# Flags of sorted rows rewritten in halves, a normalisation's power moved among row scatters, and three result scatters moved

## The chip, the cores and the metric

The kernel runs on one core of one Trainium2 chip. A core has five engines with queues of their own, each of which takes its instructions in order: TensorE (PE) for matmuls and transposes, VectorE (DVE), ScalarE (ACT), GpSimd (POOL), and SyncE (SP), which here only issues DMAs. DMAs issued by SP and the indirect DMAs issued by POOL move data between memory (HBM) and the on-chip memory. Engines wait for each other, and for DMAs, through semaphores. The metric is the time of one execution in microseconds (us) on the device, as the median of several runs.

## The reference

Four layers follow each other on an input of 8 x 256 tokens with 128 features, each with a layer normalisation in front and a residual addition behind it:

- a gated recurrent attention with 16 heads (convolutions, L2 norms, a recurrence over 256 steps),
- a linear layer with the signs of a weight,
- a causal attention over all sequences with 16 query heads and 4 key/value heads,
- a mixture of 8 experts, of which each token uses 2.

The last layer is where the change lies:

```python
logits = jnp.einsum('td,ed->te', xt, Wr)
scores = softmax(logits)
k_scores, k_ids = top_k(scores, 2)
k_w = k_scores / (k_scores.sum(-1) + eps)
g = jnp.einsum('td,efd->etf', xt, Wg)
u = jnp.einsum('td,efd->etf', xt, Wu)
out_e = jnp.einsum('etf,edf->etd', relu(g) * u, Wd)
out = sum over the two experts of k_w * out_e
x = x + out
```

(`eps` is that of the type; the shapes are 128 features and 512 hidden units per expert.)

## The kernel before

**Sorted experts.** The 2048 tokens are taken in two sets, S = 0 and 1, of 1024 tokens each. For each set DVE computes the two experts of each token and the place of each of the 2048 token copies in an order sorted by expert (`route`; the places lie in `POS`). POOL then writes the normalised tokens row by row into that order with sixteen indirect DMAs of 128 rows each into a buffer `xs` in HBM (`scat`, lines 2024 to 2039): scatter m takes block h = m % 8 of the tokens, for their first expert (k = 0, m below 8) or their second (k = 1). A row has 130 floats: 128 features, the number of the token, and in column 129 a flag, 0 for the first expert and 1024 for the second. Both are taken from the same tile `XE[S]` (named `et` for set 0 and `qb` for set 1), so column 129 has to be rewritten between the first eight scatters and the second eight, and only when the first eight have read it. In the kernel before, a memset of all eight blocks (L2036) waits for the landing of the first eight scatters, counted by a semaphore `l_sc[S]`.

**Tiles.** 23 tiles of 128 sorted rows are worked off per set, i = 0 to 45. For each tile SP loads the rows (`load`, L571, into `kc`) and the expert's weights of 768 KB (`wgt`, L581, into `AM` or `V`); PE transposes the rows (`T`, L1061), then computes two products for the hidden layer (`G` and `U`, L1069) and the output (`Y`, L1076); ACT evicts the transposed rows (L1393), applies relu (L1399) and evicts the result into one of six buffers `YB` (L1405); DVE multiplies (L1865) and computes where each row's result goes from columns 128 and 129 (`place`, L1849); POOL scatters the result into `ys` (`back`, L2044). A buffer `YB` is written again, and the indices of a result are, only when the `back` of six tiles earlier has landed. All loads of rows of a set wait until all sixteen scatters of the set have landed (line 564). At the end the two results of each token are read back and added (L1873).

**Order.** All engines walk the same list of ticks and in each tick issue their own part of its items, in the order in which the items were entered. `TB = (53, 76)`: tile i of set 0 runs at tick 53 + i, set 1 begins at tick 76; the transpose of a tile is one tick ahead, and its `Y` one behind. In ticks 43 to 52 the third layer's attention is still running (PE: L977 to L1034; exponentials on ACT: L1381). The third normalisation of the last layer (tokens 1024 to 1535, `("ex", 2)`) is entered at ticks 47 to 49: DVE's statistics at tick 47 (up to L1492), the power -0.5 on POOL at tick 47 (L1955), the scaling on DVE at tick 48 (L1504), four transposes on PE at tick 49 (L632). At one tick, the normalisations are entered ahead of the scatters, and the scatters ahead of the `back`s. Scatters of set 0 stand at ticks 43 to 46 (four each) and those of set 1 at ticks 67 to 72 (three each):

```python
for m in range(16):
    t = b + 5 + m // (3 if S else 4)
    at_tick(t, ("scat", S, m, t))
```

so in POOL's queue the power comes behind scatter 15 of set 0. A `back` is usually entered at the tick of its `Y`; those of tiles 13 to 18 are entered later, tile 13 at tick 70 and tiles 14 to 18 at tick 73 (line 353), which puts them behind scatters of set 1: tile 13's behind scatter 11 and the others behind scatter 15.

Of the kernel before, what the change touches and what calls it, by code (L numbers as in the profile page):

```python
# [22 lines left out]
NS = 23  # L23
# [10 lines left out]
def program(nc, x_d, wqkv_d, conv_d, wab_d, gate_d, wo_d, sgn_d, lay2_d, wex_d,  # L34
            ident_d, bmask_d, emask_d, lmask_d, sel_d, reset_d, out_d):
    with ExitStack() as ctx:  # L36
# [3 lines left out]
        def sem(name):  # L40
            return ctx.enter_context(nc.semaphore(name))
# [106 lines left out]
        XE = [a.rearrange("p (t n) -> p t n", t=8) for a in (etf, qbf)]  # L148
# [25 lines left out]
        l_aw, l_zero, l_rep = sem("l_aw"), sem("l_zero"), [sem(f"l_rep{q}") for q in range(NP)]  # L174
# [31 lines left out]
        s_one = sem("s_one")  # L206
# [7 lines left out]
        l_sc, l_xs, l_w, l_ys, l_g = (sem("l_sc0"), sem("l_sc1")), [sem(f"l_xs{k}") for k in range(NX)], [sem(f"l_w{k}") for k in range(6)], [  # L214
            sem(f"l_ys{k}") for k in range(6)], [sem(f"l_g{k}") for k in range(2)]
# [70 lines left out]
        TILE = [TB[i // NS] + i % NS for i in range(NTL)]  # L286
# [11 lines left out]
        def at_tick(t, *items):  # L298
            SIDE.setdefault(t, []).extend(items)
# [25 lines left out]
        for p in range(NP):  # L325
            b = 12 * p + 23
# [4 lines left out]
        for S in range(2):  # L331
            b = 12 * (2 * S + 1) + 26
            at_tick(b, ("route", S, 0))
            at_tick(b + 1, ("rexp", S), ("route", S, 1))
            at_tick(b + 2, ("route", S, 2))
            at_tick(b + 3, ("route", S, 3))
            at_tick(b + 4, ("rank", S), ("route", S, 4), ("route", S, 5))
            at_tick(b + 5, ("route", S, 6))
            at_tick(b + 6, ("route", S, 7))
            for m in range(16):  # L340
                t = b + 5 + m // (3 if S else 4)
                at_tick(t, ("scat", S, m, t))
        for i in range(NTL):
            at_tick(TILE[i] - 1, ("T", i))
# [5 lines left out]
            at_tick(TILE[i], ("U", i))  # L350
        for i in range(NTL):
            at_tick(TILE[i], ("place", i))
            at_tick({67: 70, 68: 73, 69: 73, 70: 73, 71: 73, 72: 73}.get(TILE[i] + 1, TILE[i] + 1), ("back", i))
            at_tick(max(TILE[i] - 6, TB[i // NS] - 2), ("load", i))
            at_tick(TILE[i - 6] + 2 if i >= 6 else TB[0] - 8 + i, ("wgt", i))
        for t in range(NT):
            b = TB[1] + 3 + 2 * t if t < 8 else TILE[-1] + 2
# [45 lines left out]
        def nth(ch, q, x):  # L403
            return 4 * q + 2 * ch + x
# [31 lines left out]
        def _(e):  # L436
# [116 lines left out]
            def item(kind, *a):  # L553
                if kind == "rep":
                    replicate(*a)
                elif kind == "turn":
                    ch, q, x = a
                    e.wait_ge(s_cq, nth(*a) + 1)
                    for gp in range(2):
                        r0 = 64 * gp + 48  # L560
                        e.dma_start(QT[q][r0:r0 + 3, x, :, 256 * ch:256 * ch + 256], MXT[ch][x][12 * gp:12 * gp + 12, :]).then_inc(l_mx, 16)
                elif kind == "load":
                    i, = a
                    e.wait_ge(l_sc[i // NS], 256)
                    if i >= NX:
                        e.wait_ge(s_et, i - NX + 1)
                        e.wait_ge(s_place, i - NX + 1)
                    else:
                        e.wait_ge(l_rep[3], 16 * len(REP))
                        e.wait_ge(s_p3, 2 * NP)  # L570
                    e.dma_start(XSR[i % NX], xs_d[i // NS][128 * (i % NS):128 * (i % NS) + 128, :]).then_inc(l_xs[i % NX], 16)  # L571
                elif kind == "wgt":
                    i, = a
                    e.wait_ge(s_ix2, 2 * (i // NS) + 2)
                    if i >= 6:
                        e.wait_ge(s_y, i - 5)
                    else:
                        e.wait_ge(s_x, 8 * NN)
                    row = nc.values_load(IW[i // NS][0:1, i % NS:i % NS + 1], engines=[mybir.EngineType.SP], min_val=0, max_val=896,
                                         skip_runtime_bounds_check_because="the index is 128 times a count of at most 7")  # L580
                    e.dma_start(WR[i % 6], wex_d[bass.ds(row, 128), :]).then_inc(l_w[i % 6], 16)  # L581
                elif kind == "res":
                    u, = a
                    S, half = u // 2, u % 2
                    for k in range(NY):
                        e.wait_ge(l_ys[k], 16 * len([i for i in range(NS * (S + 1)) if i % NY == k]))  # L586
                    if S:
                        e.wait_ge(s_xo, 8 * half + 8)  # L588
                    for k in range(2):
                        r = 1024 * k + 512 * half  # L590
                        e.dma_start(GB[half][:, :, k, :], ys_d[S][r:r + 512, :].rearrange("(t p) n -> p t n", p=128)).then_inc(l_g[half], 16)  # L591
                elif kind == "out":
                    t, = a
                    e.wait_ge(s_xo, 2 * t + 2)
                    e.dma_start(out_d[t // 2, (t % 2) * 128:(t % 2) * 128 + 128, :], X[:, t, :]).then_inc(s_out, 16)
# [18 lines left out]
            for t in range(NTICK):  # L614
                for it in tick(t):
                    item(*it)
# [1330 lines left out]
        def _(e):  # L1947
            def norm(key):
                i = NI[key]
                _, _, _, w, _ = NORMS[i]  # L1950
                rs = st[:, i % 2, 32:40].rearrange("p (k w) -> p k w", k=4)
                e.wait_ge(s_nvar, i + 1)
                if i:
                    e.wait_ge(s_nrs, i)
                e.tensor_tensor(rs[:, 0:w, 0], rs[:, 0:w, 0], nh[:, 0:w], ALU.pow).then_inc(s_nrs, 1)  # L1955
# [52 lines left out]
            def item(kind, *a):  # L2008
                if kind == "QQ":
                    q, = a  # L2010
                    e.wait_ge(s_p2, 2 * q + 1)
                    if q:
                        e.wait_ge(l_rep[q - 1], 16 * len(REP))
                    e.tensor_tensor(Q3, Qy, Q2, ALU.subtract).then_inc(s_p3, 1)
                elif kind == "KK":
                    q, = a
                    e.wait_ge(s_p2, 2 * q + 2)
                    if q == 0:
                        e.wait_ge(l_zero, 32)
                    e.tensor_tensor(K3, Ky[q], K2, ALU.subtract).then_inc(s_p3, 1)  # L2020
                elif kind == "stats":
                    norm(*a)
                elif kind == "scat":
                    S, m, t = a
                    h, k = m % 8, m // 8
                    e.wait_ge(s_ix2, 2 * S + 1)
                    if S:
                        e.wait_ge(s_et, t - TB[0] + 1)
                    else:
                        e.wait_ge(s_un[1], t - 6)  # L2030
                    if h == 0:
                        if k == 0:
                            e.wait_ge(l_zero, 32)
                        else:
                            e.wait_ge(l_sc[S], 128)
                        e.memset(XE[S][:, :, 129], 1024.0 * k).then_inc(s_one, 1)  # L2036
                        e.wait_ge(s_one, 2 * S + k + 4)
                    e.indirect_dma_start(xs_d[S], bass.IndirectOffsetOnAxis(ap=POS[S][:, k, h:h + 1], axis=0), XE[S][:, h, :],
                                         None).then_inc(l_sc[S], 16)
                elif kind == "back":  # L2040
                    i, = a
                    e.wait_ge(s_ye, i + 1)
                    e.wait_ge(s_place, i + 1)  # L2043
                    e.indirect_dma_start(ys_d[i // NS], bass.IndirectOffsetOnAxis(ap=IDX[i % NX], axis=0), YB[i % NY], None).then_inc(  # L2044
                        l_ys[i % NY], 16)
# [7 lines left out]
            for s in range(LAG, NN + LAG + 3):  # L2053
# [14 lines left out]
                if s == 38: item("QQ", 0)  # L2068
                if s == 39: item("KK", 0)
# [15 lines left out]
                for k in range(10):  # L2085
                    for t in MORE.get((s, k), []):
                        for it in tick(t):
                            item(*it)
# [89 lines left out]
```

## Time and profile before

| | us |
|---|---|
| median of 3 runs | 1263.94 |
| lowest and highest | 1261.47, 1265.97 |
| the profiled execution | 1270.19 |
| its span (first to last instruction) | 1268.6 |
| PE busy in it | 1110.3 |
| DVE busy | 912.0 |
| ACT busy | 796.8 |
| POOL busy | 608.3 |

The profile is one execution. Its times start at the first instruction. Busy times of PE are those of overlapping matmuls, so a busy engine need not be at its peak. The mean granted TensorE clock was 0.94 of full speed (2.4 GHz); the low level is half of that (1.2 GHz, shown as 0.50). What an idle stretch waited for is inferred from semaphores; where a wait has several conditions, the row names only the one that the profile takes as last.

### The profile page before, as it was taken

To read this page: it belongs to the slowest core of one execution; us is meant where nothing else is said; L and a number is where in the kernel's file an instruction comes from. 1 tells how busy PE (TensorE), PEld (TensorE's weight loads), DVE (VectorE), ACT (ScalarE), POOL (GpSimd) and SP (SyncE) were. 2 spreads that over 40 slices of the span, in tenths; PEclk is the share of its full clock that TensorE was granted. 3 is DMA by queue.
4 is the path that set the end of the run, shared out by engine and by line. 5 is a ranking of instruction groups with operands and counts; after the bars stand their busy time and mean duration, and the time that the engine had idled before them with its cause. 6 is when DMAs were issued, how large, how long until landed. Compare 5 with 4: busy or idle time off the path is not lost. (4 is left out here: it accounts for less than half of the span.)

```text
span 1268.6 us, 37004 instructions
## 1 busy us (share of the span) xinstructions
PE 1110.3 (88%) x14528; PEld 800.2 (63%) x14528; DVE 912.0 (72%) x1866; ACT 796.8 (63%) x1467; POOL 608.3 (48%) x1231
## 2 busy tenths in 40 slices
PE   5768899999999999999988989986879878698895
PEld 1113576776676776677677777775545444598895
DVE  5866789998899998899976787884457566143233
ACT  4756888888988888998865776753334333233331
POOL 2334366667566667567656655654010103234532
PEclk9888899999999999999988999997689888699998
DMA  9312222221222222222213222412001103278794
GB/s 205 45 44 68 56 71 54 56 73 53 54 73 53 53 58 71 50 61 61 60 43 89 54 56 70 71 33 31 8 14 22 29 8 123 80 251 308 251 343 155
DMA packets 129852, 106.45 MB, mean 84 GB/s; under 512 B 59872, under 2 KB 117344, under 8 KB 129424
## 3 DMA queue, kind: packets, MB, share of 16 engines
q1 hardware_dynamic: 127184, 98.94, 29.0%
q0 software_dynamic: 2496, 5.15, 1.1%
q8 instruction: 116, 1.90, 0.6%
q14 instruction: 56, 0.46, 0.1%
HBM read 87.17 MB, written 15.81 MB: 81 GB/s over the span
## 5 line engine op out<-in xcount | busy, mean ns | idle before, releaser
L1983 POOL TENSOR_TENSOR SU<-SU 128x14 f32<-128x14 f32 (+6 forms) x448 | 154.6, 345 | 35.1
L1979 POOL TENSOR_TENSOR SU<-SU 128x14 f32<-128x14 f32 (+6 forms) x448 | 152.3, 340 | 34.9
L1516 DVE SCALAR_TENSOR_TENSOR vc<-vy,conv,vc 128x512 f32<-128x512 f32 x192 | 152.3, 793 | 14.3 <-ACT vc L1211 13.9
L1516 DVE SCALAR_TENSOR_TENSOR kc<-ky,conv,kc 128x512 f32<-128x512 f32 x162 | 127.2, 811 | 9.9 <-ACT kc L1185 8.9
L2060 POOL TENSOR_TENSOR RR<-RR,nh 128x8 f32<-128x8 f32 x32 | 65.1, 2035 | 137.6 <-DVE RR L1658 137.5
L749 PE MATMUL pair<-SM,KQ 64*128 64x128 f32 (+1 forms) x512 | 75.3, 371 | 16.8 <-DVE AM L1586 13.4
L1865 DVE TENSOR_TENSOR vy<-bank,vc 128x512 f32<-128x512 f32 x46 | 31.8, 692 | 79.3 <-issue 51.5
L713 PE MATMUL pair<-xnT,WQ 128*128 128x512 f32 x128 | 73.8, 659 | 0.2 <-DVE SM L1535 0.2
L681 PE MATMUL pair<-xnT,WQ 128*128 128x512 f32 x128 | 70.9, 638 | 1.5 <-ACT xnT L1173 0.8
L1069 PE MATMUL bank<-YF,AM 128*128 128x128 f32 x512 | 68.9, 282 | 0.0
L1819 DVE TENSOR_REDUCE SM<-pair 128x4 f32<-128x1024 f32 x32 | 39.1, 1221 | 40.2 <-PE pair L981 40.0
L1069 PEld LDWEIGHTS bank<-YF,AM 128*128 128x128 f32 x512 | 64.8, 199 | 0.0
L749 PE MATMUL pair<-KQ 64*128 64x128 f32 (+1 forms) x512 | 64.6, 329 | 0.0
L1302 ACT ACTIVATE qb<-pair 128x512 f32<-128x512 f32 x29 | 17.3, 597 | 70.0 <-PE pair L869 70.0
L1955 POOL TENSOR_TENSOR st<-st,nh 128x4 f32<-128x4 f32 x16 | 18.9, 1184 | 84.7 <-DVE st L1492 75.8
L749 PEld LDWEIGHTS pair<-SM,KQ 64*128 64x128 f32 x512 | 39.5, 189 | 27.9 <-DVE AM L1586 19.4
L1973 POOL MEMSET SU<- 128x16 f32 x32 | 4.1, 127 | 103.3 <-DMA SU<-scratch 103.3
L2044 POOL DMA_INDIRECT ys<-YF,PP x24 | 23.3, 971 | 63.0 <-ACT YF L1405 61.5
L1586 DVE TENSOR_TENSOR AM<-pair,SM 128x512 f32<-128x512 f32 x76 | 48.7, 681 | 6.7 <-ACT SM L1263 5.0
L724 PE MATMUL pair<-ident,vc 128*128 128x128 f32 x256 | 41.0, 284 | 12.8 <-ACT vc L1215 12.8
L1206 ACT ACTIVATE vy<-pair 128x512 f32<-128x512 f32 x64 | 38.2, 598 | 21.9 <-PE pair L713 20.6
L724 PEld LDWEIGHTS pair<-ident,vc 128*128 128x128 f32 x256 | 28.7, 143 | 33.5 <-issue 29.7
(323 smaller groups left out, 3246.2 us busy)
## 6 DMA issues: line engine op xcount, KB each, us to landing
AM<-in_wex_dram SPq DMA_DIRECT2D x32, 768.0 KB, 6.3
SM<-dscr SPq DMA_DIRECT2D x58, 256.0 KB, 3.9
V<-in_wex_dram SPq DMA_DIRECT2D x14, 768.0 KB
et<-dscr SPq DMA_DIRECT2D x38, 256.0 KB, 3.7
SM<-fscr SPq DMA_DIRECT2D x64, 128.0 KB, 3.0
scratch<-AM SPq DMA_DIRECT2D x128, 48.0 KB, 1.8
SU<-scratch SPq DMA_DIRECT2D x256, 15.5 KB
xs<-in_lay_dram SPq DMA_DIRECT2D x2, 1495.0 KB, 21.1
```

Of the source, the lines that this page charges most:

```text
L681: e.matmul(kbank(t)[:, :], wqkv[:, ct * 128:(ct + 1) * 128], xT[:, p % 3, :], start=True, stop=True).then_inc(s_kproj, 1)
L713: e.matmul(vbank(v)[:, :], wqkv[:, ct * 128:(ct + 1) * 128], xT[:, (n // NG) % 3, :], start=True, stop=True).then_inc(s_vproj, 1)
L724: ins = e.transpose(bank[0][:, k * 128:(k + 1) * 128], vc[:, hh, k * 128:(k + 1) * 128], ident[:, :])
L749: ins = e.matmul(bank[(3, 1)[hh]][:, part], KQ[hp:hp + 64, m, b, 0, s0:s0 + 128], moved, start=True, stop=True)
L1069: ins = e.matmul(bank[4 if kind == "G" else 6][:, jj * 128:(jj + 1) * 128], W[:, o + jj * 128:o + jj * 128 + 128], XST[i % 2], start=True, ...
L1206: e.activation(vy[:, v % 2, :, 3:259], vbank(v)[:, :].rearrange("p (b t) -> p b t", b=2), ACT.Copy).then_inc(s_vcopy, 1)
L1516: e.scalar_tensor_tensor(c, y[:, :, k:k + 256], conv[:, ct, k:k + 1], c, ALU.mult, ALU.add).then_inc(s_c, 1)
L1586: ins = e.tensor_tensor(AM[:, hh, part, :].rearrange("p (c n) -> p c n", c=3)[:, 0:3:2, :], G[:, :].rearrange("p (k t) -> p k t", k=2), E. ...
L1819: e.tensor_reduce(MX[ch][:, x, 1, :, 2 * u - 2:2 * u], D2[ch][:, :].rearrange("p (g m t) -> p g m t", g=2, m=2), AX.X, ALU.max).then_inc(s ...
L1979: e.tensor_tensor(tmp[:, 0:k, 0:15 - k], sub[:, 0:k, k:k + 1].to_broadcast([128, k, 15 - k]), sub[:, k:k + 1, k + 1:16].to_broadcast([128, ...
L1983: e.tensor_tensor(sub[:, 0:k, k + 1:16], sub[:, 0:k, k + 1:16], tmp[:, 0:k, 0:15 - k], ALU.subtract).then_inc(s_su, 1)
L2060: e.tensor_tensor(RR[:, 1, :, :], RR[:, 0, :, :], nh[:, :].rearrange("p (t h) -> p t h", t=4), ALU.pow).then_inc(s_r2, 1)
```

## The change

1. The scatters of set 0 stand at ticks 43 (0 to 3), 44 (4 to 7), 45 (8 and 9) and 47 (10 to 15). At tick 47 the power of the normalisation `("ex", 2)` is entered ahead of them, so it comes between scatters 9 and 10 on POOL.
2. The flag column is written in three memsets per set: 0 in all eight blocks ahead of scatter 0, 1024 in blocks 0 to 3 ahead of scatter 8 when scatters 0 to 3 have landed, and 1024 in blocks 4 to 7 ahead of scatter 12 when scatters 4 to 7 have landed. For that the semaphore counts by half of the blocks (`l_sc[h // 4]`), over both sets, and the loads of rows wait for both.
3. The results of tiles 13, 14 and 15 are scattered at ticks 68, 69 and 70: in POOL's queue behind scatters 5, 8 and 11 of set 1. Tiles 16 to 18 stay at tick 73.

```diff
@@ -338,7 +338,7 @@
             for m in range(16):
-                t = b + 5 + m // (3 if S else 4)
+                t = b + 5 + m // 3 if S else b + 5 + m // 4 if m < 10 else b + 9
                 at_tick(t, ("scat", S, m, t))
@@ -350,7 +350,7 @@
             at_tick(TILE[i], ("place", i))
-            at_tick({67: 70, 68: 73, 69: 73, 70: 73, 71: 73, 72: 73}.get(TILE[i] + 1, TILE[i] + 1), ("back", i))
+            at_tick({67: 68, 68: 69, 69: 70, 70: 73, 71: 73, 72: 73}.get(TILE[i] + 1, TILE[i] + 1), ("back", i))
@@ -561,7 +561,8 @@
                 elif kind == "load":
                     i, = a
-                    e.wait_ge(l_sc[i // NS], 256)
+                    e.wait_ge(l_sc[0], 128 * (i // NS) + 128)
+                    e.wait_ge(l_sc[1], 128 * (i // NS) + 128)
@@ -2028,15 +2029,20 @@
-                    if h == 0:
-                        if k == 0:
-                            e.wait_ge(l_zero, 32)
-                        else:
-                            e.wait_ge(l_sc[S], 128)
-                        e.memset(XE[S][:, :, 129], 1024.0 * k).then_inc(s_one, 1)
-                        e.wait_ge(s_one, 2 * S + k + 4)
+                    if m == 0:
+                        e.wait_ge(l_zero, 32)
+                        e.memset(XE[S][:, :, 129], 0.0).then_inc(s_one, 1)
+                        e.wait_ge(s_one, 3 * S + 4)
+                    if m == 8:
+                        e.wait_ge(l_sc[0], 128 * S + 64)
+                        e.memset(XE[S][:, 0:4, 129], 1024.0).then_inc(s_one, 1)
+                        e.wait_ge(s_one, 3 * S + 5)
+                    if m == 12:
+                        e.wait_ge(l_sc[1], 128 * S + 64)
+                        e.memset(XE[S][:, 4:8, 129], 1024.0).then_inc(s_one, 1)
+                        e.wait_ge(s_one, 3 * S + 6)
                     e.indirect_dma_start(xs_d[S], bass.IndirectOffsetOnAxis(ap=POS[S][:, k, h:h + 1], axis=0), XE[S][:, h, :],
-                                         None).then_inc(l_sc[S], 16)
+                                         None).then_inc(l_sc[h // 4], 16)
```

## Rows read from the trace of the kernel before

**Rows 1.** The page's first part: busy us, share, instructions of an engine

```profile
PE 1110.3 (88%) x14528; PEld 800.2 (63%) x14528; DVE 912.0 (72%) x1866; ACT 796.8 (63%) x1467; POOL 608.3 (48%) x1231
```

**Rows 2.** Chain of waits that ended last: start, us, what

```profile
1230.02 1.16 PE bank L1076 x8
```

**Rows 3.** Windows: length, busy us of PE, PEld, DVE, ACT, POOL, PEclk, DMA, GB/s

```profile
1076.00:1087.00 11.00, 0.36 (x2) 0.36 (x3) 1.20 (x5) 0.17 (x1) 7.58 (x8) 0.64 0.58 201
...
1169.00:1182.00 13.00, 4.29 (x26) 4.14 (x26) 1.48 (x4) 1.43 (x4) 9.95 (x11) 0.74 0.29 96
1182.00:1253.00 71.00, 69.85 (x599) 68.58 (x599) 24.72 (x65) 27.41 (x71) 27.59 (x29) 1.00 0.87 302
```

**Rows 4.** Timeline of POOL, set 0: start, us, instruction, idle time before and releaser

```profile
1063.00 0.96 POOL L2038 DMA_INDIRECT xs<-et,PP  x1 [0.30 <-PE pair L981]
...
1068.08 0.97 POOL L2038 DMA_INDIRECT xs<-et,PP  x1 [0.31 <-issue]
1073.81 0.11 POOL L2036 MEMSET et<- 128x8 f32 x1 [4.75 <-PE pair L990]
1074.47 0.97 POOL L2038 DMA_INDIRECT xs<-et,PP  x1 [0.56 <-POOL et L2036]
...
1083.38 0.97 POOL L2038 DMA_INDIRECT xs<-et,PP  x1 [0.30 <-issue]
1084.37 1.06 POOL L1955 TENSOR_TENSOR st<-st,nh 128x4 f32<-128x4 f32 x1
```

**Rows 5.** Timeline of DVE around the third normalisation

```profile
1071.75 0.17 DVE L1492 TENSOR_SCALAR st<-st 128x4 f32<-128x4 f32 x1
1085.47 1.11 DVE L1504 TENSOR_SCALAR qb<-X,st 128x128 f32<-128x128 f32 x4 [13.55 <-POOL st L1955]
```

**Rows 6.** Timeline of PE from the normalisation to the first transposed rows

```profile
1086.64 1.11 PE L632 MATMUL bank<-ident,qb 128*128 128x128 f32 x4 [10.88 <-DVE qb L1504]
...
1096.12 0.44 PE L1061 MATMUL bank<-ident,kc 128*128 128x128 f32 x1
1097.31 0.61 PE L990 MATMUL pair<-SM 51*128 51x512 bf16 x2 [0.75 <-ACT AM L1381]
```

**Rows 7.** Timeline of SP: weight loads (L581) and loads of rows (L571)

```profile
1067.93 2.14 SPq L581 DMA_DIRECT2D AM<-in_wex_dram  x3
...
1078.75 1.22 SPq L581 DMA_DIRECT2D V<-in_wex_dram  x2
1087.72 21.68 SPq L571 DMA_DIRECT2D kc<-xs  x8
...
1180.03 1.30 SPq L571 DMA_DIRECT2D kc<-xs  x3
```

**Rows 8.** Timeline of POOL, set 1

```profile
1160.21 0.97 POOL L2038 DMA_INDIRECT xs<-qb,PP  x1 [0.30 <-issue]
1166.86 0.11 POOL L2036 MEMSET qb<- 128x8 f32 x1 [5.67 <-DMA xs<-qb,PP]
...
1172.62 0.96 POOL L2044 DMA_INDIRECT ys<-YF,PP  x1 [0.30 <-issue]
...
1177.71 0.97 POOL L2038 DMA_INDIRECT xs<-qb,PP  x1 [0.30 <-issue]
```

**Rows 9.** Timeline of PE: transposes of tiles 22, 23 and 24

```profile
1175.36 0.45 PE L1061 MATMUL bank<-ident,kc 128*128 128x128 f32 x1 [6.47 <-ACT YF L1405]
...
1182.00 0.33 PE L1061 MATMUL bank<-ident,kc 128*128 128x128 f32 x1 [2.35 <-DMA kc<-xs]
...
1184.85 0.27 PE L1061 MATMUL bank<-ident,kc 128*128 128x128 f32 x1
```

**Rows 10.** POOL's row scatters (L2038), both sets: issue to landing

```profile
DMA to landing us min/median/max: 2.3/4.2/6.5
```

**Rows 11.** Windows, columns as in rows 3: PEclk behind both stops

```profile
1092.00:1094.00 2.00, 2.00 (x26) 1.43 (x18) 0.14 (x2) 0.00 (x0) 0.00 (x0) 0.80 0.00 0
...
1178.00:1179.00 1.00, 1.00 (x10) 1.00 (x10) 0.00 (x0) 0.16 (x1) 0.70 (x2) 0.94 0.17 50
```

## Prediction, written before the changed kernel was run

> **What bounds the kernel now.** I read the page first: TensorE (PE) is busy for 1110.3 of 1268.6 us [rows 1], so a change that touches only POOL's queue can gain only where PE stands still behind POOL. The chain of waits that ended last begins at 1230, in PE's expert matmuls, which follow each other up to the scatter of the last result and the final additions [rows 2]; nothing of the change lies there, so what it gains must be a shift of everything that comes later. The windows by stage find the two places where PE stands still: 0.36 us busy out of 11 between 1076 and 1087, and 4.29 out of 13 between 1169 and 1182, while from 1182 to 1253 it is busy for 69.85 of 71 us at full clock [rows 3]. Time saved ahead of either place is therefore carried to the end, unless something else is next in line there.
>
> *First stop.* POOL issues sixteen row scatters of set 0, about 1.27 us apart. Ahead of scatter 8 it stands for 4.75 us; the row names a PE instruction as releaser, but the flags' rewrite there waits for the landing of scatters 0 to 7, and the PE condition of scatter 8 was met long before. Behind scatter 15, at 1084.37, comes the power of the third normalisation [rows 4]. DVE had its input ready at 1071.92 and then waits 13.55 us for the result [rows 5]; PE waits 10.88 us for DVE, from 1075.76 to 1086.64 [rows 6]. The loads of sorted rows, which wait for all sixteen scatters, leave SP at 1087.72 [rows 7], but the first transpose of a sorted row comes only at 1096.12: there PE's own attention work is late, not the rows.
>
> *Second stop.* In set 1 scatter 7 is issued at 1160.21 and the rewrite waits 5.67 us for the landing; one result (back 13) stands between scatters 11 and 12 and scatter 15 starts at 1177.71 [rows 8]. PE stops for 6.47 us until ScalarE may evict into the buffer of back 13 (tile 22 starts at 1175.36), and again for 2.35 us until the first rows of set 1 are loaded (tile 23 at 1182.00) [rows 9]. The second wait ends last: tile 23 needs all sixteen scatters, whatever becomes of the results.
>
> **The change, part by part: set 0.** The rewrite is halved: scatter 8 needs only scatters 0 to 3 to have landed. Scatter 3 starts at 1063.00 [rows 4] and a scatter lands 2.3 to 6.5 us after its start, 4.2 in the middle [rows 10]: by 1069.5 at the latest, when scatter 7 has just ended (1069.05) and the memset is being issued. The wait of 4.75 us goes; at worst 0.2 us of it stays. A rewrite without a wait costs 0.30 us of gap, 0.11 for the memset and up to 0.56 behind it [rows 4]: 0.7 to 1.0 us. So scatter 8 starts near 1069.9, scatter 9 at 1071.2, and it ends at 1072.2. The power stands there now, ahead of scatters 10 to 15. Its input was ready at 1071.92 [rows 5], so POOL does not wait for it; it takes 1.06 us, to 1073.3. DVE needs 1.17 us more until PE can start [rows 5, 6]: 1074.5. PE is busy until 1075.76, so up to 1.2 us of error here is hidden, and PE's stop of 10.88 us goes whole. With the same durations as before the first transpose of sorted rows could then come at 1096.12 - 10.9 = 1085.3.
>
> What is late next is the rows. POOL goes on: scatters 10 and 11 from 1073.6, a second rewrite (scatters 4 to 7 had landed by 1073.81 [rows 4], so no wait), scatters 12 to 15; the last starts at 1073.6 + 5 x 1.27 + 0.7 = 1080.6, against 1083.38: 4.75 saved, 1.36 paid for the power with its gap, 0.7 for the memset. How long it takes to land is the open price. Before, SP's load left 4.34 us after that start [rows 4, 7]; scatter 7, among three weight loads issued from 1067.93, took 5.73; the bounds are 2.3 and 6.5 [rows 10]. Two weight loads issued from 1078.75 [rows 7] still run at this time (DMA share 0.58 between 1076 and 1087 [rows 3]) and the scatter now falls further into them, so I take 5.0: load at 1085.6. From a load's issue to the transpose it is 1.97 us where nothing else is late (1180.03 to 1182.00 [rows 7, 9]): 1087.6. This is later than 1085.3, so the load decides, and the shift is 1096.12 - 1087.6 = **8.5 us**; with 2.3 us PE decides and it is 10.8, with 6.5 it is 7.0. Between the first and the second transpose PE waits 0.75 us for an exponential [rows 6], which will be long done when the rows come: **0.8 us** more.
>
> **Set 1 and the three results.** The wait of 5.67 us goes for the same reason (scatter 3 has 7 us to land). Backs 13, 14 and 15 now stand ahead of scatters 6, 9 and 12; one of them was ahead of scatter 12 already, so two more are in front of scatter 15, 2 x 1.27 = 2.54 us, and one more rewrite, 0.7. Scatter 15 starts at 1177.71 - 5.67 + 2.54 + 0.7 = 1175.3, **2.4 us** earlier. Its landing I leave at 2.3 us (1177.71 to the load at 1180.03 [rows 7, 8]): as before, SP stands at the load of tile 23 and issues no weights behind it; at 6.5 us, as under traffic, the 2.4 turn into a loss of 1.8. The results themselves save nothing: buffers for tiles 19 to 21 are free in time, so PE goes through tile 22 at once, at 1168.9 where it stops now (1175.36 - 6.47), and 2.85 us later, as long as a tile takes (1182.00 to 1184.85 [rows 9]), stops at 1171.7 for tile 23, until 1179.6. Two stops with work between them become one of 8 us.
>
> That has a price of its own. After the stop of 10.88 us the granted clock was low (half) until about 1092.8, 6.2 us into the new work; after the one of 6.47 us until about 1178.1, 2.7 us in [rows 11]. After the 2.35 us stop it was full at once, and tile 23 ran at full clock [rows 3]. So before, the low clock fell on tile 22, which had time; now it falls on tile 23, which has none: half of 2.7 to 6.2 us is 1.4 to 3.1 us, and I take **2.2 us** of loss. The Trainium skill, page TensorE: Matmul & The Clock Gate, section HAM oscillation, says that a long wait for DMA between bursts of matmuls throttles the clock, so that the next burst starts cold. By it this change, which joins two waits into a longer one, pays at tile 23; by the row of the 2.35 us stop it would pay nothing and the sum would be 2.2 us better.
>
> Sum: 8.5 + 0.8 + 2.4 - 2.2 = **9.5 us**. The profiled execution took 1270.19 us (span 1268.6 and 1.6 around it), 6.25 above the median of three, 1263.94; I take the stops as equal in both, so 1260.7 for a profiled run and **1254.4** for the median.
>
> **The rivals.** *Scatters land quickly* (2.3 us). PE then decides at the first stop: 10.8 + 0.8 + 2.4 - 1.4 = 12.6, 1251.3. For it: scatter 15 of set 1. Against: two weight loads in flight. The Trainium skill, page DMA: Bandwidth & Descriptors, section Anatomy of one DMA, has a fit for DMAs of this path, 2.0 us and the bytes by 436 GB/s, which gives an estimate of 2.15 us for 65 KB and so this case; the trace's middle of 4.2 us [rows 10] is against it.
>
> *Scatters land slowly* (6.5 us) in both sets: 7.0 + 0.8 - 1.8 - 3.1 = 2.9, 1261.0. For it: scatter 7's 5.73 us among weight loads. Against: SP issues none while it stands at tile 23.
>
> *The halved rewrite does not do what it says*: scatter 8 waits as long as before. Then the power ends at 1077.8 and PE's first stop shrinks only by 7.6 us; scatter 15 starts at 1085.2, the rows come at 1091.5: shift 4.6 + 0.8; in set 1 two backs and a memset are added without relief, -3.2, and -2.2 for the clock: 0.0, 1263.9. Against it: the landing times.
>
> *The other side: six scatters wait behind the power.* POOL takes its queue in order; if the power's input comes late, scatters 10 to 15, the loads and all sorted rows wait, and each us costs one. It eats the whole gain if the statistics come after 1072.2 + 9.5 = 1081.7, and is over 0.3% slower after 1085.5 (1267.7). For it: the margin is only 0.3 us. Against: they end at 1071.92 [rows 5], in work that the change does not touch.
>
> **How the numbers follow.** Forecast 0.62, quick landing 0.15, slow landing 0.12, halves without effect 0.06, scatters behind a late power 0.05. About 0.3% (3.8 us) is what a measurement can tell from no change. Slow landing straddles that, two thirds beyond it: faster 0.85, same 0.10, slower 0.05. The forecast's own range is 1252 to 1257; with both landing cases it is 1250 to 1261, which leaves the last two cases and the tails out.
>
> **What would show it.** Right: POOL's gap ahead of scatter 8 under 1 us in both sets; the power near 1072 and PE's 10.88 us wait gone; the first transpose some 9 us earlier and released by the load of sorted rows; tile 22 without a wait, one PE stop of about 8 us ahead of tile 23 and a low clock just behind it. Wrong: DVE's statistics late at the power; a scatter's landing over 6 us; more than one wait on result buffers between tiles 19 and 23.

## The result and the profile after

The changed kernel takes 1255.75 us (median of 12 runs, 1247.86 to 1261.12); the kernel before took 1266.3 us in the runs beside it (12 runs, 1261.47 to 1271.82). The ratio is 0.9915, with a 95% interval of 0.989 to 0.994: 10.8 us of 1266.3, between 7.6 and 13.9. The forecast was 9.5 us and 1254.4.

The profiled execution of the changed kernel has a span of 1258.1 us. Executions reach the first flag memset of set 0 at different times though all code ahead of it is the same (1058.54 before, 1059.18 after, and in the experiments between 1050.87 and 1059.76), so stage times below count from that memset: from there to the end it is 1268.6 - 1058.54 = 210.06 us before and 1258.1 - 1059.18 = 198.92 us after, 11.14 us less.

The windows by stage (length, busy us of PE, PEld, DVE, ACT and POOL, PEclk, DMA share, GB/s) answer to [rows 3]:

```profile
1076.00:1087.00 11.00, 5.92 (x100) 3.74 (x88) 2.28 (x3) 4.04 (x5) 4.25 (x6) 0.82 0.66 222
...
1160.00:1172.00 12.00, 5.16 (x35) 4.94 (x34) 1.51 (x4) 1.63 (x5) 9.26 (x11) 0.71 0.47 147
1172.00:1243.00 71.00, 69.97 (x591) 68.90 (x590) 24.56 (x64) 26.77 (x70) 23.78 (x25) 0.98 0.85 295
```

PE now works through more than half of the stretch in which it had stood still (5.92 us of 11 instead of 0.36), but the second stop is still there, and the clock behind it is no longer full (0.98 on average, where it was 1.00).

POOL's timeline of set 0 answers to [rows 4]. (Lines of the changed kernel: L2034, L2038 and L2042 are the three memsets, L2044 the row scatters, L2050 the results, L1956 the power.)

```profile
1068.72 0.97 POOL L2044 DMA_INDIRECT xs<-et,PP  x1 [0.30 <-issue]
1069.69 0.12 POOL L2038 MEMSET et<- 128x4 f32 x1
1070.09 0.97 POOL L2044 DMA_INDIRECT xs<-et,PP  x1 [0.28 <-POOL et L2038]
1071.37 0.97 POOL L2044 DMA_INDIRECT xs<-et,PP  x1 [0.31 <-issue]
1072.66 1.04 POOL L1956 TENSOR_TENSOR st<-st,nh 128x4 f32<-128x4 f32 x1 [0.32 <-DVE st L1493]
...
1080.47 0.97 POOL L2044 DMA_INDIRECT xs<-et,PP  x1 [0.30 <-issue]
```

The wait of 4.75 us ahead of scatter 8 is gone: the memset begins in the instant in which scatter 7 ends, and from scatter 7 to scatter 8 it is 1.37 us against 1.27 between others. The power stands behind scatter 9 and starts 12.35 us earlier, counted from the first memset (13.48 us behind it instead of 25.83).

SP's and PE's timelines of the first stop (as [rows 7] and [rows 6]):

```profile
1079.33 1.23 SPq L582 DMA_DIRECT2D V<-in_wex_dram  x2
1086.31 13.90 SPq L572 DMA_DIRECT2D kc<-xs  x8
```

```profile
1076.28 0.66 PE L633 MATMUL bank<-ident,qb 128*128 128x128 f32 x4
...
1088.15 0.48 PE L1062 MATMUL bank<-ident,kc 128*128 128x128 f32 x1 [5.12 <-DMA kc<-xs]
...
1090.78 0.42 PE L1062 MATMUL bank<-ident,kc 128*128 128x128 f32 x1
```

The normalisation's transposes follow PE's earlier work without a wait. What is late next is what the forecast named: the first transpose of sorted rows waits 5.12 us for their load, and the load leaves SP 1086.31 - 1080.47 = 5.84 us after the start of the last scatter.

The chain of waits that ended last (start, us, what) now passes through the last row scatter of each set, with the time until it had landed:

```profile
1080.47 5.78 DMA xs<-et,PP
...
1165.22 2.31 DMA xs<-qb,PP
```

Set 1 on POOL and on PE (as [rows 8] and [rows 9]):

```profile
1152.28 0.97 POOL L2044 DMA_INDIRECT xs<-qb,PP  x1 [0.30 <-issue]
1153.25 0.12 POOL L2038 MEMSET qb<- 128x4 f32 x1
1153.65 0.97 POOL L2044 DMA_INDIRECT xs<-qb,PP  x1 [0.28 <-POOL qb L2038]
1154.92 0.97 POOL L2050 DMA_INDIRECT ys<-YF,PP  x1 [0.30 <-issue]
...
1165.22 0.97 POOL L2044 DMA_INDIRECT xs<-qb,PP  x1 [0.31 <-issue]
```

```profile
1159.53 0.27 PE L1062 MATMUL bank<-ident,kc 128*128 128x128 f32 x1
...
1169.42 0.47 PE L1062 MATMUL bank<-ident,kc 128*128 128x128 f32 x1 [6.84 <-DMA kc<-xs]
...
1174.81 0.42 PE L1062 MATMUL bank<-ident,kc 128*128 128x128 f32 x1
1175.02 1.17 PE L1070 MATMUL bank<-YF,V 128*128 128x128 f32 x8
```

Tile 22 (1159.53) no longer waits; tile 23 waits once, for 6.84 us, and takes 5.39 us (1169.42 to 1174.81) where it took 2.85 before. The granted clock says why: it falls to 0.50, the lower level (1.2 GHz), within the stop and stays there until tile 23's work is done (windows, columns as above):

```profile
1165.00:1169.00 4.00, 0.00 (x0) 0.00 (x0) 0.00 (x0) 0.00 (x0) 2.91 (x3) 0.50 0.22 66
1169.00:1175.00 6.00, 5.58 (x26) 5.58 (x27) 0.00 (x0) 1.15 (x3) 3.87 (x4) 0.50 0.86 267
1175.00:1176.00 1.00, 1.00 (x10) 1.00 (x9) 0.81 (x2) 0.28 (x1) 0.00 (x0) 0.88 0.98 406
```

### The profile page after: what moved, and what is told of

The parts are those of the page before. It is cut to its first block, busy times and chain, and to the rows that moved or that the text cites. A ratio compares the mean times of both kernels' runs of the same rounds, so it can differ in the third digit from the quotient of the medians.

```text
span 1258.1 us, 37052 instructions
## 1 busy us (share of the span) xinstructions
PE 1110.7 (88%) x14528; PEld 797.4 (63%) x14528; DVE 910.8 (72%) x1866; ACT 796.6 (63%) x1467; POOL 608.9 (48%) x1233
## 4 chain that ended last, share of the span: by engine, by line
PE 53%; DVE 22%; issue 11%; ACT 6%; POOL 4%; DMA 2%; SPq 1%; DVEq 0%; POOLq 0%; ACTq 0%
PE bank L1070 6%; PE pair L750 6%; DVE vc L1517 4%; PE bank L1024 3%; PE pair L714 3%; PE bank L1077 3%; DVE AM L1587 3%; DVE kc L1517 3%; PE bank L897 2%; PE bank L802 2%; PE bank L844 2%; PE bank L852 2%; PE pair L868 2%; PE bank L791 2%; PE bank L868 2%
## 5 line engine op out<-in xcount | busy, mean ns | idle before, releaser
L714 PE MATMUL pair<-xnT,WQ 128*128 128x512 f32 x128 | 75.8, 675 | 0.2 <-DVE SM L1536 0.2
L682 PE MATMUL pair<-xnT,WQ 128*128 128x512 f32 x128 | 72.4, 651 | 1.5 <-ACT xnT L1174 0.8
L1956 POOL TENSOR_TENSOR st<-st,nh 128x4 f32<-128x4 f32 x16 | 18.9, 1182 | 85.3 <-DVE st L1493 76.5
L2050 POOL DMA_INDIRECT ys<-YF,PP x24 | 23.2, 968 | 57.4 <-ACT YF L1406 55.8
L1992 POOL TENSOR_TENSOR SM<-KQ,SM 128x512 f32<-128x512 f32 x32 | 46.9, 1465 | 5.6 <-DMA SM<-fscr 5.6
```

The costliest lines, as they stand in the source:

```text
L682: e.matmul(kbank(t)[:, :], wqkv[:, ct * 128:(ct + 1) * 128], xT[:, p % 3, :], start=True, stop=True).then_inc(s_kproj, 1)
L714: e.matmul(vbank(v)[:, :], wqkv[:, ct * 128:(ct + 1) * 128], xT[:, (n // NG) % 3, :], start=True, stop=True).then_inc(s_vproj, 1)
L1992: e.tensor_tensor(KT2[:, n % 2], KQ[:, n % RK, :, 0, :], FB[:, n % 2, :].rearrange("p (b t) -> p b t", b=2), ALU.mult).then_inc(s_kt, 1)
```

## The experiments

Two theories stood against each other. Mine: both stops end with the last row scatter of their set; the halved rewrite and the power's place bring it and PE's other work forward, and the moved results only add to the queue ahead of it. The rival: the moved results are what removes the 6.5 us stop ahead of tile 22. Four kernels take the change apart, four test what is left of the stops, two ask what a part is worth in another surrounding. The table holds, for each profiled execution, times in us from the first flag memset of set 0, read from the same rows as above (start of the last row scatter of a set on POOL, of the first load of sorted rows on SP, of a tile's transpose on PE, and the end of the span), and the ratio to the kernel before. The stage times come from one execution of each kernel, the ratios from all runs.

| kernel | last scatter, set 0 | load of rows | tile 0 | tile 21 | last scatter, set 1 | tile 23 | tile 25 | end | ratio (95% interval) |
|---|---|---|---|---|---|---|---|---|---|
| before | 24.84 | 29.18 | 37.58 | 107.29 | 119.17 | 123.46 | 129.20 | 210.06 | 1 |
| changed | 21.29 | 27.13 | 28.97 | 97.45 | 106.04 | 110.24 | 118.63 | 198.92 | 0.9915 (0.989 to 0.994) |
| 1 halves and power | 21.31 | 27.37 | 29.21 | 97.62 | 103.68 | 109.83 | 115.61 | 196.00 | 0.9888 (0.9852 to 0.9924) |
| 2 power only | 25.91 | 28.22 | 30.10 | 97.84 | 109.44 | 113.64 | 119.38 | 200.04 | 0.9918 (0.9892 to 0.9944) |
| 3 halves only | 19.93 | 24.87 | 31.71 | 100.36 | 106.44 | 112.27 | 118.13 | 199.03 | 0.9894 (0.9861 to 0.9926) |
| 4 results only | 24.84 | 27.97 | 37.58 | 107.28 | 120.78 | 124.92 | 132.96 | 213.42 | 1.0037 (1.0012 to 1.0062) |
| 5 changed, weights later | 21.31 | 23.68 | 25.51 | 94.05 | 102.66 | 106.82 | 115.26 | 195.86 | 0.9884 (0.9848 to 0.992) |
| 6 changed, stop filled | 21.28 | 27.03 | 28.85 | 97.39 | 105.99 | 110.35 | 116.09 | 196.50 | 0.9874 (0.9838 to 0.9911) |
| 7 as 1, weights later | 21.31 | 23.68 | 25.51 | 94.00 | 100.59 | 106.77 | 112.51 | 192.85 | 0.9835 (0.9798 to 0.9872) |
| 8 as 7, stop filled | 21.30 | 23.66 | 25.44 | 94.02 | 101.15 | 105.58 | 111.32 | 191.64 | 0.9866 (0.9829 to 0.9903) |
| 9 power only, weights later | 25.99 | 28.30 | 30.10 | 97.83 | 109.35 | 113.66 | 119.41 | 200.18 | 0.994 (0.9913 to 0.9968) |
| 10 before, weights later | 24.59 | 26.98 | 37.44 | 107.22 | 118.11 | 122.37 | 128.12 | 208.91 | 1.0014 (0.9985 to 1.0042) |

**1. Halves and power, results as before.** Against the changed kernel:

```diff
-            at_tick({67: 68, 68: 69, 69: 70, 70: 73, 71: 73, 72: 73}.get(TILE[i] + 1, TILE[i] + 1), ("back", i))
+            at_tick({67: 70, 68: 73, 69: 73, 70: 73, 71: 73, 72: 73}.get(TILE[i] + 1, TILE[i] + 1), ("back", i))
```

> The halved rewrite and the moved power of the changed kernel, with the results of tiles 13 to 15 scattered where the kernel before has them. My theory: both stops end with the last row scatter of their set, and the moved results only put two more scatters (2.5 us) ahead of it in set 1 and join two PE stops into one long one. Then the last row scatter of set 1 starts 2.5 us earlier than in the changed kernel, PE stops for about 3 us ahead of tile 22 and 2 us ahead of tile 23, the clock stays high or nearly, and the kernel is 2.5 to 5 us faster than the changed one: 13 to 15 us faster than before. Rival: the moved results are what takes the 6.5 us stop away; then this stop returns ahead of tile 22, and the kernel is at most 8 us faster than before, slower than the changed one.

Measured: 0.9888, and 196.00 us from the first memset to the end, 2.92 less than the changed kernel and 14.06 less than before. The last scatter of set 1 starts 2.36 us earlier. PE's timeline shows a stop ahead of tile 22 again, but none ahead of tile 23, which follows at once.

```profile
1162.12 0.30 PE L1062 MATMUL bank<-ident,kc 128*128 128x128 f32 x1 [4.65 <-ACT YF L1406]
...
1166.63 0.27 PE L1062 MATMUL bank<-ident,kc 128*128 128x128 f32 x1
1166.74 1.06 PE L1070 MATMUL bank<-YF,V 128*128 128x128 f32 x8
```

The rival falls: with the results where they were the kernel is not slower than the changed one. That it is faster stands on the profile; the two intervals of the ratio overlap. Three expectations missed: the stop ahead of tile 22 is 4.65 us, not 3, there is none of 2 us ahead of tile 23, and the low clock falls on tile 22 (4.51 us instead of 2.9), as the windows show:

```profile
1162.00:1163.00 1.00, 0.88 (x6) 0.91 (x7) 0.54 (x1) 0.28 (x1) 0.72 (x1) 0.86 0.20 67
1163.00:1164.00 1.00, 1.00 (x7) 1.00 (x6) 0.00 (x0) 0.09 (x1) 0.97 (x1) 0.50 0.26 69
```

My theory does not hold for the second stop of this kernel: it ends when the result of tile 13 has landed (issued at 1155.29, landed 6.33 us later), and the last row scatter decides nothing there. So only 0.41 us of the difference to the changed kernel arise by tile 23 (109.83 instead of 110.24); 2.61 come from the clock, as from tile 23 to tile 25 it takes 5.78 us instead of 8.39, and 0.1 goes again behind tile 25.

**2. The power alone.** Against the kernel before:

```diff
-                t = b + 5 + m // (3 if S else 4)
+                t = b + 5 + m // 3 if S else b + 5 + m // 4 if m < 10 else b + 9
```

> The kernel before with one change: scatters 10 to 15 of set 0 one tick later, so that the power comes ahead of them; the flags are rewritten whole as before. My theory: POOL still stands 4.8 us ahead of scatter 8, the power ends near 1077.8 instead of 1085.4, PE's first stop shrinks from 10.9 to some 3.3 us, but the last scatter of set 0 starts 1.4 us later than before, so tile 0's transpose comes at about 1091.5: 4.5 to 6 us faster than before. Set 1 as before. Rival (the position of the power is all there is in set 0): 8 to 9.5 us faster.

Measured: 0.9918 and 10.02 us less from the memset to the end: outside my 4.5 to 6 us, and over the rival's 8 to 9.5. POOL still waits 4.71 us ahead of scatter 8, as expected; but the last scatter, which starts later than in all other kernels but kernel 9, lands fast:

```profile
1085.67 0.97 POOL L2038 DMA_INDIRECT xs<-et,PP  x1 [0.30 <-issue]
```

```profile
1087.98 13.20 SPq L571 DMA_DIRECT2D kc<-xs  x8
```

```profile
1089.86 0.33 PE L1061 MATMUL bank<-ident,kc 128*128 128x128 f32 x1 [1.31 <-DMA kc<-xs]
```

It takes 2.31 us to the load instead of 5.84, so 4.6 us of delay on POOL cost only 1.1 at tile 0. The weight loads are nearly over by then: the DMA share is 1.00 from 1084 to 1086 and 0.23 from 1086 to 1088. PE stops for 1.31 us only and tile 0 starts at full clock (0.33 us for the transpose, against 0.48); the clock falls behind that, with PE at work, and is back at full by 1094:

```profile
1088.00:1090.00 2.00, 0.53 (x3) 0.23 (x3) 0.50 (x2) 1.13 (x2) 0.00 (x0) 1.00 0.36 70
1090.00:1092.00 2.00, 2.00 (x9) 1.29 (x9) 0.00 (x0) 0.76 (x2) 0.00 (x0) 0.62 0.56 130
1092.00:1094.00 2.00, 2.00 (x12) 2.00 (x12) 0.42 (x1) 0.82 (x2) 0.00 (x0) 0.53 0.03 8
```

Tile 21 is only 0.4 us behind the changed kernel.

**3. The halved rewrite alone.** It is kernel 1 with the tick line of the kernel before:

```diff
-                t = b + 5 + m // 3 if S else b + 5 + m // 4 if m < 10 else b + 9
+                t = b + 5 + m // (3 if S else 4)
```

> The kernel before with the rewrite in halves alone: the power stays behind scatter 15 of set 0 and the results where they were. My theory: in set 0 the last scatter starts at 1078.7, the power ends at 1081, and PE's first stop is 6.3 instead of 10.9 us, with the clock low behind it: 4.5 us gained there. In set 1 the last scatter starts 5.5 us earlier and tile 23 comes 4.5 to 5.5 us earlier. Together 8 to 10 us faster than before, nearly what the whole change gives. Rival (the second stop belongs to the results): 4 to 5.5 us faster only.

Measured: 0.9894, and 11.03 us by stage time, of which 6.9 by tile 21 (107.29 to 100.36) and 11.2 at tile 23. The first stop is 6.04 us, near the 6.3 expected; tile 23 comes 4.3 us earlier over and above, a little short of the 4.5 to 5.5 expected, without any result moved. The gain by tile 0 was 5.9 instead of 4.5 us, and the whole gain lies over the 8 to 10 expected. As in kernel 1, PE stops only ahead of tile 22 (3.47 us, for a result's buffer) and not ahead of tile 23.

**4. The results alone.** Against the kernel before:

```diff
-            at_tick({67: 70, 68: 73, 69: 73, 70: 73, 71: 73, 72: 73}.get(TILE[i] + 1, TILE[i] + 1), ("back", i))
+            at_tick({67: 68, 68: 69, 69: 70, 70: 73, 71: 73, 72: 73}.get(TILE[i] + 1, TILE[i] + 1), ("back", i))
```

> The kernel before with the results of tiles 13 to 15 moved alone. My theory: nothing is gained in set 0; in set 1 the last scatter starts 2.5 us later and tile 23 with it, PE stops once, for about 13 us, and runs at the low clock behind it for 3 to 6 us: 3.5 to 5.5 us slower than before. Rival (the moved results take the 6.5 us stop away): 3 to 6 us faster than before.

Measured: 1.0037, slower by 1.5 to 7.9 us of 1269; by stage time 3.36. The 6.47 us stop ahead of tile 22 does go, as the rival said, and PE waits 11.69 us at tile 23 instead. The loss is a little under the 3.5 to 5.5 us expected, because the last scatter starts 1.61 instead of 2.5 us later: POOL's wait for the rewrite, 5.67 us before, is 4.74 here, so it hides 0.93 us of the result that now stands ahead of it. PE's timeline:

```profile
1161.65 0.27 PE L1061 MATMUL bank<-ident,kc 128*128 128x128 f32 x1
...
1176.40 0.47 PE L1061 MATMUL bank<-ident,kc 128*128 128x128 f32 x1 [11.69 <-DMA kc<-xs]
...
1181.55 0.27 PE L1061 MATMUL bank<-ident,kc 128*128 128x128 f32 x1
```

The results are the part of the change that costs time, with the halved rewrite (2.92 us) and without (3.36).

**5. The changed kernel with two weight loads later.** The loads for tiles 4 and 5 go behind the first six loads of rows:

```diff
-            at_tick(TILE[i - 6] + 2 if i >= 6 else TB[0] - 8 + i, ("wgt", i))
+            at_tick(TILE[i - 6] + 2 if i >= 6 else TB[0] if i >= 4 else TB[0] - 8 + i, ("wgt", i))
```

> The changed kernel with the weight loads of tiles 4 and 5 issued behind the first six loads of rows instead of among the scatters of set 0. In the changed kernel the last scatter of set 0 needs 5.84 us from its start to SP's load of rows, while those two loads run. My theory: the traffic sets that time; without it 2.3 to 4 us remain, the first transpose comes 2 to 3.5 us earlier, PE's stop ahead of it shrinks from 5.1 to 2 or 3 us, and the kernel is 2 to 5 us faster than the changed one, 13 to 16 us faster than before. Rival: the landing is slow of itself (a queue of sixteen scatters); then 5 to 6 us remain and the time is that of the changed kernel, 10 to 11 us faster than before.

Measured: 0.9884; 3.06 us less than the changed kernel by stage time, while the intervals of the two ratios overlap. POOL, SP and PE:

```profile
1077.25 0.97 POOL L2044 DMA_INDIRECT xs<-et,PP  x1 [0.30 <-issue]
```

```profile
1079.62 2.77 SPq L572 DMA_DIRECT2D kc<-xs  x6
```

```profile
1081.45 0.47 PE L1062 MATMUL bank<-ident,kc 128*128 128x128 f32 x1 [1.61 <-DMA kc<-xs]
```

The last scatter starts at the same point (21.31) and the load follows 2.37 us later instead of 5.84: the weights were what its landing waited behind. The rival falls. The other kernels agree: with the two loads behind the rows (kernels 5 and 7 to 10) it is 2.31 to 2.39 us, with them in their old place 2.31 (kernel 2) to 6.06 (kernel 1). Beside the loads it also varies between executions, 4.34 us before and 3.13 in kernel 4, which are the same up to there.

**6. The changed kernel with the stop filled.**

```diff
                 if kind == "T":
+                    if i == 23:
+                        for _ in range(30):
+                            e.matmul(bank[3][96:128, :], identb[:, 0:32], idle[:, :], start=True, stop=True)
                     e.wait_ge(l_xs[i % NX], 16 * (i // NX) + 16)
```

> The changed kernel with 30 matmuls of no use (512 columns, into a free bank of PSUM) on PE ahead of the transpose of tile 23, 6.4 us at full clock, in the stop of 6.84 us. My theory: the granted clock stays high, tile 23 takes 2.9 us instead of 5.4, and the kernel is 2 to 2.6 us faster than the changed one, 12.5 to 13.5 us faster than before. Rival: tile 23 is slow for another reason (weights that come late); then it takes over 4 us here too, at full clock with waits between its matmuls, and nothing is gained.

Measured: 0.9874; 2.42 us less than the changed kernel by stage time. PE's timeline:

```profile
1161.87 6.65 PE L1062 MATMUL pair<-idle,identb 128*32 128x512 bf16 x30
1168.95 0.33 PE L1065 MATMUL bank<-ident,kc 128*128 128x128 f32 x1 [0.43 <-DMA kc<-xs]
...
1171.80 0.27 PE L1065 MATMUL bank<-ident,kc 128*128 128x128 f32 x1
```

Tile 23 takes 2.85 us instead of 5.39, after a wait for the same load of rows, and the granted clock is full throughout:

```profile
1164.00:1168.00 4.00, 4.00 (x20) 1.82 (x19) 0.00 (x0) 0.00 (x0) 3.08 (x4) 1.00 0.16 51
1168.00:1172.00 4.00, 3.57 (x30) 3.08 (x29) 0.00 (x0) 1.15 (x3) 3.01 (x4) 1.00 0.75 205
```

So its slowness was the low clock. The gain over the changed kernel stands on the stage times, as the intervals of the two ratios overlap.

**7 and 8. Combinations.** Kernel 1 with the weights of kernel 5, and the same with 20 such matmuls ahead of tile 22:

```diff
                 if kind == "T":
+                    if i == 22:
+                        for _ in range(20):
+                            e.matmul(bank[3][96:128, :], identb[:, 0:32], idle[:, :], start=True, stop=True)
                     e.wait_ge(l_xs[i % NX], 16 * (i // NX) + 16)
```

> Halved rewrite and moved power, results where the kernel before has them, and the two weight loads behind the loads of rows. My theory: the gains add, 14.1 us of the first two by the profile and 2 to 5 us of the weights: 16 to 19 us faster than before. Rival (landing slow of itself): 14 us.

> The same with 20 useless matmuls (4.3 us) ahead of the transpose of tile 22, where PE stops for 4.65 us until a result has landed. My theory: tile 22 runs at full clock and takes 2.9 instead of 4.5 us: 1 to 1.6 us faster than without them, 17 to 20 us faster than before, unless the wait for set 1's rows takes it back at tile 23 (then equal). Rival: no difference.

Measured: 0.9835 for kernel 7 (1248.64 us against 1270.57), the lowest ratio of all and clear of the changed kernel's interval; 17.21 us by stage time, where the sum of the two gains was 14.06 + 3.06. Kernel 8 is 1.21 us shorter by stage time, as expected, but its ratio of 0.9866 is not lower; the intervals overlap, and whether the filling helps there stays open.

**9 and 10. The same weights in other surroundings.** Kernel 2 and the kernel before, each with the weight line of kernel 5.

> The moved power of the changed kernel without the halved rewrite and without the moved results, and the weight loads of tiles 4 and 5 behind the loads of rows. It tells what the halved rewrite is worth in set 0 once the landing of the last scatter is quick. My theory: the last scatter starts 25.9 us after the first flag memset as with the power alone, it lands in 2.3 us with or without the two weight loads, and the first transpose comes at 30.1 as there: the weights give nothing, 10 us faster than before. So with the weights out of the way the halved rewrite is worth 4.6 us in set 0 (25.5 against 30.1), and with them in the way 1.1 us. Rival (the weights slow every kernel's first transposes): the first transpose 2 to 3 us earlier, 12 to 13 us faster than before.

> The kernel before with only those two weight loads behind the loads of rows. My theory: PE's attention work behind the late power decides the first transpose there, 37.6 us after the first flag memset, so earlier rows save nothing: same time as before within 0.3%. Rival: the loads decide and it is 2 to 3 us faster.

Measured: 200.18 us against 200.04 with the power alone (0.994 against 0.9918, overlapping), tile 0 at 30.10 in both; and 1.0014 (0.9985 to 1.0042) for the kernel before. In the kernel before the load of rows leaves 2.2 us earlier, but tile 0 starts only 0.14 us earlier; the 1.15 us by stage time arise in set 1, and the ratio does not show them. So the two loads cost 3 us by stage time where the last scatter falls among them, and nothing at tile 0 where it comes after them or PE is late for another reason. The halved rewrite, beside the moved power, is worth 30.10 - 25.51 = 4.6 us at tile 0 with the weights out of the way (kernels 9 and 7), and 30.10 - 29.21 = 0.9 us with them in it (kernels 2 and 1).

## Why the prediction was right, step by step, and where steps missed

The time, the sign and the order of the stops were right; the sum is near the measured one in part by luck, as errors of its terms cancel. The terms, by differences of the table's stage times:

- *Set 0, tile 0 (8.5 us forecast):* 37.58 - 28.97 = 8.61. The size is right by luck, through two errors of opposite sign. The rewrite without a wait was costed at 0.7 us and costs 0.1, as the memset starts in the instant in which the scatter ahead of it ends; mainly by this the last scatter starts 3.55 instead of 2.8 us earlier. Its landing was taken as 5.0 us and took 5.84. That the load of rows and not PE decides there was right: tile 0 waits 5.12 us for it.
- *Tile 0 to tile 1 (0.8 us):* the wait for the exponential is gone, 3.41 - (1090.78 - 1088.15) = 0.78. Not forecast: another 0.45 us up to tile 2. Before, the granted clock was low again (0.50) until 1103.0, 3.5 us behind the start of tile 1; now it is low until 1093.3, 2.5 us behind it.
- *Set 1 up to tile 23 (2.4 us):* from tile 21 it takes 12.79 instead of 16.17 us: 3.38. The mis-sized term is again the rewrite, 0.7 us in the sum and 0.1 measured (1153.65 - 1152.28 = 1.37 between scatters 7 and 8); the first rewrite of the set, which the sum left at its old cost but for the wait, got 0.3 us cheaper too (a gap of 0.28 instead of 0.56 us behind the memset). The landing was forecast at 2.3 us and took 2.37.
- *The clock at tile 23 (-2.2 us):* from tile 23 to tile 25 it takes 8.39 instead of 5.74 us: -2.65. One stop of 6.84 us where 8 were forecast, and the low clock for 5.8 us behind it (1169.42 to 1175.2 by the window with 0.88). Kernel 6 shows that this is the clock: with PE kept busy the loss is gone. The rule of the Trainium skill that the prediction weighed (TensorE: Matmul & The Clock Gate, section HAM oscillation) holds here: the granted clock is 0.50 when work begins again. The row of the 2.35 us stop, by which the cost would have been nothing, was not the one to go by. Kernel 1 differs: behind 4.65 us without work the clock was still full when tile 22 began and fell to 0.50 within its first microsecond.
- *The rest:* from tile 25 to the end 80.29 instead of 80.86 us; it is between 80.29 and 80.90 in the twelve kernels, and no run shows why. Sum 8.61 + 0.78 + 0.45 + 3.38 - 2.65 + 0.57 = 11.14.

The rival of a halved rewrite without effect was sized wrongly, and with it the share of each part. It put a kernel in which scatter 8 still waits at 0.0 us: 5.4 gained in set 0, 3.2 lost in set 1 and 2.2 to the clock. Kernel 2, which keeps that wait and does not have the moved results, gains 9.45 us by tile 21, and the moved results without the halved rewrite cost 3.36 us (kernel 4), where it had 2.5 of queue and 2.2 of clock for them. The step that failed in set 0 is above all the landing of the last scatter, 4.3 us taken from the kernel before; it was 2.31, because by then the weight loads were nearly over. The last scatter also started 0.75 us earlier than that rival had it. So the power's place alone is worth nearly what the whole change gives (10.02 us, of which 9.45 by tile 21), and so is the halved rewrite alone (11.03 us, of which 6.93 by tile 21 and the rest at the second stop): each clears the first stop in part, and what is next in line takes the rest.

The prediction said that the moved results save nothing, and charged them 2.5 us of queue and 2.2 us of clock. Against kernel 1 they cost 2.92 us, 2.61 of it by the clock: the queue matters less, as without them the result of tile 13 is what ends the second stop. The slow landing was left as a rival for both sets; it came true in set 0 only, near its bound (5.84 of 6.5), where the weights run, and not in set 1, where SP issues none. The estimate of 2.15 us from the Trainium skill's fit (DMA: Bandwidth & Descriptors, section Anatomy of one DMA) is near what a scatter takes with no weights beside it (2.31 to 2.37 us in kernels 2, 5 and 9), and far from the 5.84 us beside them. The same page says in its section Issuing engines are not separate DMA queues that DMAs of all issuing engines share the same 16 DMA engines and interleave, and kernel 5, where two loads issued by SP moved away and POOL's scatter landed in 2.37 us, agrees.

Two smaller points. The prediction put slow landing at 2.9 us, short of the 3.8 us that a measurement can tell from no change, and yet counted two thirds of that rival's chance as faster; this does not follow from its sum. And one of its signs of being wrong came: a row scatter took 6.1 us to land (6.5 before). It was not the last of its set, for which the loads wait (5.78 and 2.31 us in the chain of waits), so it cost the forecast nothing.

## What to carry to other kernels

Cost a moved instruction by what is queued behind it up to the transfer that the next stage waits for, and look what else is on the DMA engines when that transfer lands: an earlier issue among bulk loads can land hardly earlier, and moving loads that are not urgent behind it gave 3 us by stage time here for one line. A part that takes away a visible wait can still cost time if the wait that ends last is another one: test each part alone, and read the sum of a stage, not the wait that went. Ask also on which work the low clock behind a stop falls: before, it fell on tile 22, ahead of another wait of 2.35 us; with the results moved it fell on tile 23, which had no wait behind it to hide in, and cost 2.65 us.

## What the runs showed of the hardware that I had not expected

- A small memset between two indirect DMAs on POOL costs 0.10 us of its queue, not its own 0.12 plus two gaps: from scatter 7 to scatter 8 it is 1.37 us with the memset and 1.27 between scatters without one. In the kernel before, the rewrite behind its wait of 4.75 us had a gap of 0.56 us from the memset to the scatter [rows 4], against 0.28 here. The wait alone is not the reason, as the first memset of set 0, behind an idle time of 30.66 us, has a gap of 0.30; the cause stays open.
- The length of a stop alone does not tell the clock behind it. Tile 0 ran at the low clock after a wait of 1.61 us in kernel 5 (granted clock 0.50 from 1081 to 1083), and tile 23 at full clock after 2.35 us in the kernel before (1.00).
- The clock can fall when PE is already at work again: in kernel 1, 4.65 us without work were followed by a granted clock of 0.86 in tile 22's first microsecond and 0.50 in the next three; in kernel 2, a wait of 1.31 us by 1.00, then 0.62 and 0.53. In the changed kernel it fell 2.4 us behind PE's last matmul, within the stop.
